# Four K/V tiles of the second layer moved from the first route into the start of the second attention, with the list inversions earlier among the remaining tiles

## The chip, the core and the metric

The kernel runs on one core of a Trainium2 chip. A core has TensorE (PE: matrix products and transposes, into PSUM), VectorE (DVE), ScalarE (ACT), GpSimd (POOL) and SyncE (SP, which here only issues DMA transfers). The engines run their own instruction lists and wait for each other through semaphores. The metric is the device time of one execution in microseconds (us), as the median of several runs.

## The reference

Two layers, each a cross attention and a mixture of experts, on 16 tiles of 128 tokens with 256 features, all in float32:

```python
x = x + L0_xattn(layernorm(x), ctx, ctx, bias, bias, ...)   # 16 heads of 16, biases from outside
x = x + L0_ffn(layernorm(x))                                # 14 experts, hidden 512, top 2
x = x + L1_xattn(layernorm(x), ctx, ctx, mask)              # own Wq, Wk, Wv, Wo, the same ctx
x = x + L1_ffn(layernorm(x))                                # shared expert + 8 experts, hidden 1024, top 2
# in L1_xattn:  k = ctx @ Wk.T ;  v = ctx @ Wv.T
```

Keys and values of the second layer depend on `ctx` alone (`ctx_1024`, 16 tiles of 128 x 256), and on nothing that the first layer computes. So they can be made at any time before the second attention reads them.

## The kernel before, in words

`build` runs the phases one after the other, with a barrier of all engines after each (`end_phase`, L69): setup, first attention, **first route** (`route_and_project`, L1467), **first experts** (`experts`, L1712), **second attention** (`attention1`, L745), then the second route with the shared expert, and the second experts. Within a phase each engine has its own list, written out by hand; every wait is a `wait_ge` on a semaphore. An engine that waits holds all that stands behind it in its list.

**First route.** Two things run side by side. VectorE works out which slot of 128 rows each token goes to (`route_slots`), and then the list of tokens of each slot: for each of 8 chunks it makes two masks (`mark_places` L1411, `mark_slots` L1421, two buffers each, so that the masks of chunk n wait for inversion n - 2), TensorE multiplies them (`invert_places`, L1432, 8 products of 45 columns each, an inversion), and after the eighth VectorE turns the sum into the lists `src` and `dst` (`slot_rows`, L1440 to L1450). GpSimd waits for the lists and starts two gathers of rows (`gather_first`, L1459, and L1455). Beside that, TensorE makes K and V of the second layer, tile by tile: transposes of the context (`turn`, L1537), then 8 products for K (L1546) and 4 for V (L1549); ScalarE copies the transposed context (`ctx_out`, L1512) and the result (`kv_out`, L1519). SP loads the context four tiles ahead (L1496), stores K and V to a DRAM tensor `keys_values` (L1505), and loads one expert's first weights (512 KB, L1264) in each of its first 14 turns. TensorE's order: tile b's projection, then the transposes for tile b + 2, and, for b from 9 to 12, two inversions:

```python
if 9 <= b < 9 + len(place_chunks(r)) // 2:
    for n in (2 * (b - 9), 2 * (b - 9) + 1):
        invert_places(pe, r, n, T, place_ready, slot_ready, inverted)
```

**First experts.** TensorE transposes two gathered tiles of rows (L1807), VectorE copies them (L1916), waits for all expert weights (L1940) and copies the first expert's weights to `wp` (L1924); then TensorE goes through 45 slots of 128 rows (L1844 up, L1854 down). SP has no work in this phase for the first layer.

**Second attention.** For each tile: GpSimd and VectorE combine the experts' outputs with the tokens and normalize (fetch of `y` L813, L1094 to L1106, L848 to L873); TensorE transposes the normalized tile (`bring`, L907), projects the queries (L914), makes the scores (L928) into the four banks `S`, transposes E in four groups (`turn_e`, L939), multiplies by V (L949), and projects out. ScalarE evacuates these (L1032, L1038, L1053) and makes the exps (L1046), VectorE the minima (L1113). ScalarE starts with the load of its table (L1026). SP loads K of a tile in 8 pieces (L830) and V in one (L834), in the order tile 0's K and V, fetch of y for tile 4, tile 1's K and V, fetch for tile 5 and so on; before the first of them it waits until all 16 tiles of `keys_values` are stored (L823).

Of the kernel before, what the change touches and what calls it, by code (L numbers as in the profile page):

```python
# [28 lines left out]
CHUNK = 4  # L29
AHEAD = 4  # L30
ON_DVE = 10
LOAD_ORDER = (0, 10, 1, 2, 11, 3, 4, 12, 5, 6, 13, 7, 14, 8, 9, 15)
# [21 lines left out]
def build(nc, a, out):  # L54

    with ExitStack() as top:
# [38 lines left out]
        c["yg"] = nc.dram_tensor("token_outputs", (TOPK * B * P + max_slots(14) * P, D), F32, kind="Internal").ap()  # L95
        c["kv_stored"] = [nc.alloc_semaphore(f"kv_stored{i}") for i in range(2)]
        c["hn_stored"] = [nc.alloc_semaphore(f"hn_stored{layer}") for layer in range(2)]

        moe0 = Moe(0, 14, 512, a["L0_ffn_w1"], a["L0_ffn_w2"], a["L0_ffn_b2"], ACT.Gelu)
        moe1 = Moe(1, 8, 1024, a["L1_ffn_Wfc"], a["L1_ffn_Wproj"], a["L1_ffn_bproj"], ACT.Gelu_apprx_tanh)  # L100
        with ExitStack() as keep:
# [15 lines left out]
            with ExitStack() as held:  # L117
                weights = expert_w2(nc, alloc(held), moe0)
                attention0(nc, sem, alloc, a, c, weights, moe0)
                end_phase()  # L120
                expert_w1(alloc(held), moe0, weights)
                route_and_project(nc, sem, alloc, a, c, moe0, routing, weights)
                end_phase()
                experts(nc, sem, alloc, c, moe0, routing, weights)
                end_phase()
# [619 lines left out]
def attention1(nc, sem, alloc, a, c, routing, shared, moe):  # L745

    E = moe.E
    with ExitStack() as stack:
# [26 lines left out]

        S, TE, O, IN, Y = bank[0:4], bank[4], bank[5], bank[6], bank[7]
        wq, wo = c["WT"][:, 4], c["WT"][:, 7]
        scale = HD ** -0.5  # L780
# [8 lines left out]
        in_done, xT_ready, q_done, q_ready = sem("in_done"), sem("xT_ready"), sem("q_done"), sem("q_ready")  # L789
        s_done = sem("s_done")  # L790
        mn_ready, e_ready, et_done, eT_ready, o_done = (
            [sem(f"{name}{g}") for g in groups] for name in ("mn_ready", "e_ready", "et_done", "eT_ready", "o_done"))
# [16 lines left out]
        def _(sp):  # L809
# [12 lines left out]
            for i in two:  # L822
                sp.wait_ge(c["kv_stored"][i], 16 * (B // 2))  # L823
            for b in range(B):
                par = b % 2
                if b >= 2:
                    sp.wait_ge(s_done, b - 1)
# [70 lines left out]
        @block.tensor  # L898
        def _(pe):
            def bring(b):  # L900
                pe.wait_ge(xn_ready, b + 1)
                if b >= 4:
                    pe.wait_ge(hT_ready, b - 3)
                elif b >= 1:
                    pe.wait_ge(q_ready, b)
                for i in range(DC):
                    last = pe.transpose(IN[:, i * P:(i + 1) * P], xn[b % 2][:, i * P:(i + 1) * P], c["ident"][:])  # L907
                last.then_inc(in_done, 1)
# [9 lines left out]
            def scores(b):  # L918
                par = b % 2
                pe.wait_ge(q_ready, b + 1)  # L920
                pe.wait_ge(k_loaded[par], 16 * 8 * (b // 2 + 1))
                if b >= 1:
                    for g in groups:
# [61 lines left out]
            def logits(b):  # L985
# [7 lines left out]
                last.then_inc(lg_done, 1)  # L993

            for b in range(-1, B + 3):
                if has(b):
# [27 lines left out]
        @block.scalar  # L1024
        def _(act):
            act.activation(warm[:], c["mhalf"][:, 0:1], ACT.Exp)  # L1026

            def in_out(b):
# [20 lines left out]
            def et_out(b, g):  # L1049
                act.wait_ge(et_done[g], b + 1)  # L1050
                if b >= 1:
                    act.wait_ge(o_done[g], b)
                act.activation(ET[:, HG * g:HG * g + HG].rearrange("p h t -> p (h t)"), TE[:], ACT.Copy  # L1053
                               ).then_inc(eT_ready[g], 1)
# [35 lines left out]
        def _(dve):  # L1090
# [26 lines left out]
            def et_out(b):  # L1117
                g = NG - 1
                dve.wait_ge(et_done[g], b + 1)
                if b >= 1:  # L1120
                    dve.wait_ge(o_done[g], b)
                dve.tensor_copy(ET[:, HG * g:HG * g + HG].rearrange("p h t -> p (h t)"), TE[:]).then_inc(eT_ready[g], 1)

# [343 lines left out]
def route_and_project(nc, sem, alloc, a, c, moe, routing, weights):  # L1467

    with ExitStack() as stack:
        sb = alloc(stack)  # L1470
        two = range(2)
        r = route_buffers(sb, moe, weights)
# [19 lines left out]
        def _(sp):  # L1492
# [4 lines left out]
            for b in range(4):  # L1497
                load_ctx(b)
            for b in range(B):
                if b < moe.E:  # L1500
                    load_w1(sp, moe, weights, b)
                if b + 4 < B:
                    load_ctx(b + 4)
                sp.wait_ge(kv_ready, b + 1)
                sp.dma_start(c["kv"][b], kv_sb[b % 2][:]).then_inc(kv_stored[b % 2], 16)  # L1505
        @block.scalar
        def _(act):
# [16 lines left out]
            ctx_out(1)  # L1524
            for b in range(B):
                kv_out(b)
                if b + 2 < B:
                    ctx_out(b + 2)

        @block.tensor  # L1530
        def _(pe):
# [22 lines left out]
            turn(1)  # L1554
            for b in range(B):
                project(b)
                if b == 0:
                    route_ranks(pe, c, moe, r, R, both_ready, ranks_done)
                if b + 2 < B:
                    turn(b + 2)  # L1560
                if 9 <= b < 9 + len(place_chunks(r)) // 2:
                    for n in (2 * (b - 9), 2 * (b - 9) + 1):
                        invert_places(pe, r, n, T, place_ready, slot_ready, inverted)

# [146 lines left out]

def experts(nc, sem, alloc, c, moe, routing, weights, shared=None, out=None):  # L1712

# [6 lines left out]
    with ExitStack() as stack:  # L1720
# [32 lines left out]
        @block.sync  # L1753
        def _(sp):
            if out is not None:
                for i in two:
# [207 lines left out]


def token_rows(rows, b):

# [25 lines left out]
```

## Time and profile before

| what | us |
|---|---|
| median of 3 runs (1013.17 to 1015.44) | 1013.5 |
| the profiled execution's own time | 1014.64 |
| its span in the profile | 1012.9 |
| last matmul of the first attention to first of the route | 198.25 to 201.65 |
| first route, TensorE's first transpose to the experts' first | 201.65 to 249.88 |
| first experts, to the entry of the second attention | 249.88 to 427.34 |
| second attention, to the next phase's first transpose | 427.34 to 580.77 |

All times in the timelines are from the start of the span of this one profiled execution. A timeline row has the start, the duration, the engine, the line and operation, what is written and read, the number of instructions merged in it, and in brackets how long the engine had been idle before and what released it. Matmuls are pipelined, so rows of TensorE overlap a little. PEclk is TensorE's granted clock as a share of 2.4 GHz: 0.5 is the lower level, 1.2 GHz.

### The profile page before, as it was taken

The page shows a single profiled execution, that of the slowest core. Times are in us where ns is not written, and L with a number is a line of the kernel's source. Part 1 is how long each engine was busy: PE and PEld are TensorE (multiplying, and loading weights), DVE is VectorE, ACT ScalarE, POOL GpSimd, SP SyncE. Part 2 cuts the span into 40 slices and gives each one's busy share as a digit, 9 for nine tenths or more (in the row PEclk, how much of TensorE's full clock was granted, in tenths as well). Part 3 has the DMA queues.
Part 4 walks back from the last instruction along what each step waited for, and adds up shares of the span by engine and source line. Part 5 has one row for each costly group of instructions (what it writes and reads, how often), then busy time and mean ns, then how long its engine had stood idle before and what let it go on. Part 6 is the DMA issues. An engine that isn't in the chain of part 4 may idle for free. (4 is left out here: it accounts for less than half of the span.)

```text
span 1012.9 us, 25302 instructions
## 1 busy us (share of the span) xinstructions
PE 927.1 (92%) x7420; PEld 833.0 (82%) x7421; DVE 493.1 (49%) x2085; ACT 504.0 (50%) x1434; POOL 412.5 (41%) x534
## 2 busy tenths in 40 slices
PE   2799999688999999669999799998999999999993
PEld 2588888477999999647788599997999999999993
DVE  3588878654333343259999562212332323232315
ACT  2487778332333344259999453343434344343433
POOL 1877787301455555445665240001333333232314
PEclk9799999899999999869999799999999999999997
DMA  5866564187122222235221099000110111111107
GB/s 180 273 190 209 179 197 147 39 295 245 53 72 70 70 68 71 70 88 174 87 73 53 19 377 329 2 11 17 33 40 31 38 35 36 36 36 36 36 17 254
DMA packets 101322, 108.54 MB, mean 107 GB/s; under 512 B 9064, under 2 KB 87546, under 8 KB 100986
## 3 DMA queue, kind: packets, MB, share of 16 engines
q1 hardware_dynamic: 92272, 85.15, 26.1%
q0 software_dynamic: 8064, 22.03, 6.7%
q8 instruction: 40, 0.66, 0.3%
q10 hardware_dynamic: 906, 0.37, 0.1%
q14 instruction: 40, 0.33, 0.1%
HBM read 86.02 MB, written 21.50 MB: 106 GB/s over the span
## 5 line engine op out<-in xcount | busy, mean ns | idle before, releaser
L1844 PEld LDWEIGHTS experts_bank<-xT,wp 128*128 128x128 f32 x1968 | 236.4, 195 | 8.7 <-issue 4.6
L1844 PE MATMUL experts_bank<-xT,wp 128*128 128x128 f32 x1968 | 237.2, 278 | 4.0 <-DVE wp L1924 4.0
L1895 ACT ACTIVATE Hn<-experts_bank,vecT 128x128 f32<-128x128 f32 x312 | 114.3, 367 | 168.1 <-PE experts_bank L1844 146.5
L1776 POOL DMA_INDIRECT token_outputs<-yb,dst x84 | 95.1, 1132 | 215.2 <-DVE yb L1936 215.2
L1455 POOL DMA_INDIRECT rows<-token_rows,src x84 | 90.5, 1077 | 220.2 <-DVE dst L1450 119.4
L1854 PE MATMUL experts_bank<-w,Hn 128*128 x624 | 142.8, 382 | 0.0
L1936 DVE TENSOR_TENSOR yb<-experts_bank,b 128x256 f32<-128x256 f32 x84 | 35.7, 425 | 211.1 <-PE experts_bank L1854 211.1
L1924 DVE COPY wp<-w 128x1024 f32 x123 | 87.5, 712 | 96.7 <-PE experts_bank L1844 95.5
L1854 PEld LDWEIGHTS experts_bank<-w,Hn 128*128 128x128 f32 x624 | 115.4, 190 | 15.9 <-issue 0.2
L1895 ACT ACTIVATE hid<-experts_bank,vecT 128x128 f32<-128x128 f32 x180 | 65.6, 367 | 102.8 <-PE experts_bank L1854 77.6
L1854 PE MATMUL experts_bank<-w,hid 128*128 x360 | 85.0, 379 | 0.0
L1046 ACT ACTIVATE E<-U,mn 128x128 f32<-128x128 f32 x256 | 79.6, 392 | 3.2 <-DVE mn L1113 3.2
L596 ACT ACTIVATE E<-U,mn 128x128 f32<-128x128 f32 x256 | 79.8, 399 | 0.0
L383 POOL TENSOR_TENSOR fs<-fs,amb 128x1024 f32<-128x1024 f32 x32 | 75.7, 2367 | 0.3 <-DMA fs<-in_fside_Bx16xSxS_dram 0.3
L1854 PEld LDWEIGHTS experts_bank<-w,hid 128*128 128x128 f32 x360 | 65.0, 190 | 7.0
L1679 ACT ACTIVATE hid<-shared_bank,vecT 128x128 f32<-128x128 f32 x112 | 41.0, 367 | 56.8 <-PE shared_bank L1638 49.8
L1113 DVE CUSTOM_DVE_ANT_0 U<-attn_bank,M 128x128 f32<-128x128 f32 x256 | 57.8, 287 | 7.8 <-PE attn_bank L928 7.6
L665 DVE CUSTOM_DVE_ANT_0 U<-attn_bank,fs 128x128 f32<-128x128 f32 x256 | 57.5, 285 | 6.3 <-PE attn_bank L470 6.1
L1638 PE MATMUL shared_bank<-xT,w_shared 128*128 128x128 f32 x448 | 54.1, 281 | 0.0
L1638 PEld LDWEIGHTS shared_bank<-xT,w_shared 128*128 128x128 f32 x448 | 52.8, 196 | 0.2
L1647 PE MATMUL shared_bank<-w_shared,hid 128*128 128x256 f32 x224 | 50.5, 379 | 0.0
L1647 PEld LDWEIGHTS shared_bank<-w_shared,hid 128*128 128x128 f32 x224 | 41.5, 190 | 5.1
(266 smaller groups left out, 1461.6 us busy)
## 6 DMA issues: line engine op xcount, KB each, us to landing
fs<-in_fside_Bx16xSxS_dram SPq DMA_DIRECT2D x32, 512.0 KB, 4.4
w<-in_L_ffn_w_dram SPq DMA_DIRECT2D x28, 512.0 KB
w<-in_L_ffn_Wfc_dram SPq DMA_DIRECT2D x8, 1024.0 KB, 13.8
w<-in_L_ffn_Wproj_dram SPq DMA_DIRECT2D x8, 1024.0 KB, 12.6
ctx<-in_ctx_dram SPq DMA_DIRECT2D x32, 128.0 KB, 4.9
token_rows<-Hn SPq DMA_DIRECT2D x32, 128.0 KB, 3.1
keys_values<-WT SPq DMA_DIRECT2D x16, 256.0 KB, 3.8
y<-token_outputs SPq DMA_DIRECT2D x16, 256.0 KB, 3.2
```

The costliest lines, as they stand in the source:

```text
L383: pool.tensor_tensor(fs[b % 2][:, heads], fs[b % 2][:, heads], bcast(amb[:, b:b + 1], [P, 8, P]), ALU.add).then_inc(bias_ready[half], 1)
L596: last = act.activation(E_[:, h], U[:, h], ACT.Exp, bias=mn[b % 2][:, h:h + 1], scale=-1.0)
L1046: last = act.activation(E_[:, h], U[:, h], ACT.Exp, bias=mn[b % 2][:, h:h + 1], scale=-1.0)
L1113: last = dve.tensor_tensor_reduce(U[:, h], scores_of(h), c["M1"][:], -1.0, BIG, ALU.add, ALU.min, mn[b % 2][:, h:h + 1])
L1455: pool.indirect_dma_start(out=weights["rows"][:, n % 2], out_offset=None, in_=c["hn"], in_offset=bass.IndirectOffsetOnAxis(ap=routing["src ...
L1638: last = pe.matmul(HB[f % 4][:, 0:P], w1[:, i, f * P:(f + 1) * P], xT[n % 2][:, i], start=(i == 0), stop=(i == DC - 1))
L1647: last = pe.matmul(Y[n % 2][:, 0:D], hid[n % 2][:, f], w2[:, f], start=(f == 0), stop=(f == FC - 1))
L1776: pool.indirect_dma_start(out=c["yg"], out_offset=bass.IndirectOffsetOnAxis(ap=routing["dst"][:, n:n + 1].bitcast(U32), axis=0), in_=yb[n ...
L1844: last = pe.matmul(HB[f % 4][:, 0:P], piece[:, i, (f % CF) * P:(f % CF + 1) * P], xT[par][:, i], start=(i == 0), stop=(i == DC - 1))
L1854: last = pe.matmul(Y[par][:, 0:D], hid[par][:, f], weights["w2"][:, bass.ds(e * (FC * D) + f * D, D)], start=(f == 0), stop=(f == FC - 1))
L1895: act.activation(hid[par][:, f], HB[f % 4][:, 0:P], moe.act, bias=bias).then_inc(hid_ready, 1)
L1924: dve.tensor_copy(wp[par if NP == 1 else q][:], of[:, :, q * PIECE:(q + 1) * PIECE]).then_inc(wp_ready, 1)
```

## The change

`LATE = 4`. The first route makes and stores K and V for tiles 0 to 11 only. Its inversions, two after each projection, stand after tiles 8 to 11 instead of 9 to 12. SP's loop still runs over 14 turns, for the 14 weight loads. The context of tiles 12 to 15 is loaded by SP at the start of the first experts phase, into a part of `WT` that is free by then. TensorE makes their K and V at the start of the second attention, ahead of all else in its list, into the score banks `S`; transposed context is kept in `U`, the result in `ET`, buffers of the attention that are free until its first tile gets there. SP stores them after tile 0's loads and the fetch of tile 4, and tile 1's loads follow. Scores of tile 0 wait until the last is evacuated, ScalarE's and VectorE's copies of tile 0's transposed E into `ET` until all stores have landed.

```diff
+LATE = 4
...
-                experts(nc, sem, alloc, c, moe0, routing, weights)
+                experts(nc, sem, alloc, c, moe0, routing, weights, late=a["ctx_1024"])
...  (attention1)
+        late_T = [U[:, 2 * i:2 * i + 2] for i in range(LATE)]
+        late_kv = [ET[:, 4 * i:4 * i + 4].rearrange("p h t -> p (h t)") for i in range(LATE)]
...  (SP)
             for i in two:
-                sp.wait_ge(c["kv_stored"][i], 16 * (B // 2))
+                sp.wait_ge(c["kv_stored"][i], 16 * ((B - LATE + 1 - i) // 2))
             for b in range(B):
                 par = b % 2
+                if b == 1:
+                    for i in range(LATE):
+                        sp.wait_ge(late_kv_ready, i + 1)
+                        sp.dma_start(c["kv"][B - LATE + i], late_kv[i]).then_inc(c["kv_stored"][(B - LATE + i) % 2], 16)
+                if b == B - LATE:
+                    for i in two:
+                        sp.wait_ge(c["kv_stored"][i], 16 * (B // 2))
...  (TensorE)
+            def turn_late(i):
+                if i >= 2:
+                    pe.wait_ge(late_T_ready, i - 1)
+                for ci in range(DC):
+                    last = pe.transpose(S[i % 2][:, ci * P:(ci + 1) * P], late_context(c, i)[:, ci * P:(ci + 1) * P],
+                                        c["ident"][:])
+                last.then_inc(late_turned, 1)
+
+            def project_late(i):
+                pe.wait_ge(late_T_ready, i + 1)
+                if i >= 2:
+                    pe.wait_ge(late_kv_ready, i - 1)
+                to = S[2 + i % 2]
+                for co in range(DC):
+                    for ci in range(DC):
+                        pe.matmul(to[:, co * P:(co + 1) * P], wk[:, ci, co * P:(co + 1) * P], late_T[i][:, ci],
+                                  start=(ci == 0), stop=(ci == DC - 1))
+                for ci in range(DC):
+                    last = pe.matmul(to[:, D:2 * D], late_T[i][:, ci], wv[:, ci], start=(ci == 0), stop=(ci == DC - 1))
+                last.then_inc(late_kv_done, 1)
...  (scores)
-                if b >= 1:
+                if b == 0:
+                    pe.wait_ge(late_kv_ready, LATE)
+                else:
                     for g in groups:
                         pe.wait_ge(mn_ready[g], b)
...
+            pe.wait_ge(c["late_loaded"], 16 * LATE)
+            turn_late(0)
+            turn_late(1)
+            for i in range(LATE):
+                project_late(i)
+                if i + 2 < LATE:
+                    turn_late(i + 2)
             for b in range(-1, B + 3):
...  (ScalarE)
+            def late_T_out(i):
+                act.wait_ge(late_turned, i + 1)
+                act.activation(late_T[i].rearrange("p c t -> p (c t)"), S[i % 2][:, 0:D], ACT.Copy).then_inc(late_T_ready, 1)
+
+            def late_out(i):
+                act.wait_ge(late_kv_done, i + 1)
+                act.activation(late_kv[i], S[2 + i % 2][:], ACT.Copy).then_inc(late_kv_ready, 1)
+
             act.activation(warm[:], c["mhalf"][:, 0:1], ACT.Exp)
+            late_T_out(0)
+            late_T_out(1)
+            for i in range(LATE):
+                late_out(i)
+                if i + 2 < LATE:
+                    late_T_out(i + 2)
...  (et_out, on ScalarE and on VectorE)
                 if b >= 1:
                     act.wait_ge(o_done[g], b)
+                else:
+                    for i in two:
+                        act.wait_ge(c["kv_stored"][i], 16 * (B // 2))
...  (route_and_project, N = B - LATE; SP)
-            for b in range(B):
+            for b in range(max(N, moe.E)):
                 if b < moe.E:
                     load_w1(sp, moe, weights, b)
-                if b + 4 < B:
+                if b + 4 < N:
                     load_ctx(b + 4)
-                sp.wait_ge(kv_ready, b + 1)
-                sp.dma_start(c["kv"][b], kv_sb[b % 2][:]).then_inc(kv_stored[b % 2], 16)
+                if b < N:
+                    sp.wait_ge(kv_ready, b + 1)
+                    sp.dma_start(c["kv"][b], kv_sb[b % 2][:]).then_inc(kv_stored[b % 2], 16)
...  (TensorE; ScalarE's loop is cut to N in the same way)
-            for b in range(B):
+            chunks = len(place_chunks(r))
+            for b in range(N):
                 project(b)
                 if b == 0:
                     route_ranks(pe, c, moe, r, R, both_ready, ranks_done)
-                if b + 2 < B:
+                if b + 2 < N:
                     turn(b + 2)
-                if 9 <= b < 9 + len(place_chunks(r)) // 2:
-                    for n in (2 * (b - 9), 2 * (b - 9) + 1):
-                        invert_places(pe, r, n, T, place_ready, slot_ready, inverted)
+                first = chunks - 2 * (N - b)
+                for n in range(max(first, 0), first + 2):
+                    invert_places(pe, r, n, T, place_ready, slot_ready, inverted)
...  (experts, SP)
+            if late is not None:
+                for i in range(LATE):
+                    sp.dma_start(late_context(c, i), late[B - LATE + i]).then_inc(c["late_loaded"], 16)
...
+def late_context(c, i):
+    return c["WT"][:, 2 + i // 2].rearrange("p c d -> p (c d)")[:, i % 2 * D:(i % 2 + 1) * D]
```

## Rows read from the trace of the kernel before

**Rows 1.** The page: busy time of each engine over the whole span.
```profile
PE 927.1 (92%) x7420; PEld 833.0 (82%) x7421; DVE 493.1 (49%) x2085; ACT 504.0 (50%) x1434; POOL 412.5 (41%) x534
```
**Rows 2.** Timeline of PE, first route and entry of the experts.
```profile
203.28 1.91 PE L1546 MATMUL route_bank<-WT 128*128 128x128 f32 x8
...
206.53 0.54 PE L1314 MATMUL route_bank<-both,before 128*128 128x224 f32 x2
...
207.29 0.38 PE L1537 MATMUL route_bank<-ident,ctx 128*128 128x128 f32 x2
...
209.27 0.38 PE L1537 MATMUL route_bank<-ident,ctx 128*128 128x128 f32 x2
...
226.54 0.44 PE L1537 MATMUL route_bank<-ident,ctx 128*128 128x128 f32 x2 [1.04 <-DMA ctx<-in_ctx_dram]
...
229.11 1.88 PE L1432 MATMUL route_bank<-in_slot,is_place 128*128 128x45 f32 x16
...
240.40 1.88 PE L1432 MATMUL route_bank<-in_slot,is_place 128*128 128x45 f32 x16
...
249.88 0.63 PE L1807 MATMUL experts_bank<-ident,rows 128*128 128x128 f32 x4 [2.03 <-PEq L69]
252.48 6.24 PE L1844 MATMUL experts_bank<-xT,wp 128*128 128x128 f32 x32 [1.97 <-DVE wp L1924]
```
**Rows 3.** Timelines of DVE, POOL and ACT, 230 to 252 us.
```profile
230.14 0.69 DVE L1411 TENSOR_TENSOR is_place<-iota_p,place 128x512 f32<-128x512 f32 x1 [9.98 <-PE route_bank L1432]
...
242.32 0.21 DVE L1440 TENSOR_SCALAR row<-route_bank 128x45 f32<-128x45 f32 x1 [1.65 <-PE route_bank L1432]
...
251.64 1.45 DVE L1924 COPY wp<-w 128x1024 f32 x2 [0.56 <-issue]
...
245.41 0.95 POOL L1455 DMA_INDIRECT rows<-token_rows,src  x1 [0.31 <-issue]
...
247.88 0.60 ACT L1519 ACTIVATE WT<-route_bank 128x512 f32<-128x512 f32 x1 [1.16 <-PE route_bank L1549]
```
**Rows 4.** SP's last weight load; all weight loads (L1264) to landing; window 234 to 236.
```profile
241.38 0.43 SPq L1264 DMA_DIRECT2D w<-in_L_ffn_w_dram  x1
...
DMA to landing us min/median/max: 5.1/13.8/15.2
...
234.00:236.00 2.00, 2.00 (x18) 1.95 (x18) 2.00 (x7) 0.00 (x0) 0.00 (x0) 1.00 1.04 374
```
**Rows 5.** The store of K and V (L1505) that SP issued at 244.77.
```profile
DMA to landing us min/median/max: 2.5/2.5/2.5
```
**Rows 6.** Timelines of PE, ACT and SP, second attention.
```profile
435.70 0.69 PE L907 MATMUL attn_bank<-ident,xn 128*128 128x128 f32 x2 [13.04 <-POOL xn L856]
436.86 2.07 PE L914 MATMUL attn_bank<-xT,WT 128*128 128x128 f32 x8 [0.47 <-ACT xT L1032]
439.40 2.09 PE L928 MATMUL attn_bank<-kside,qT 32*128 32x256 f32 x16 [0.47 <-ACT qT L1038]
...
443.86 1.11 PE L939 MATMUL attn_bank<-ident,E 128*128 128x128 f32 x4 [1.75 <-ACT E L1046]
445.30 2.08 PE L914 MATMUL attn_bank<-xT,WT 128*128 128x128 f32 x8 [0.32 <-ACT xT L1032]
...
455.47 1.15 PE L928 MATMUL attn_bank<-kside,qT 32*128 32x256 f32 x16
...
427.34 1.28 ACT L1026 ACT_TABLE_LOAD   x1 [7.64 <-PEq L69]
...
434.31 3.73 SPq L830 DMA_DIRECT2D kside<-keys_values  x8
```
**Rows 7.** Windows (us, five engines busy, PEclk, DMA share, GB/s); one PE row.
```profile
257.50:258.00 0.50, 0.50 (x7) 0.50 (x6) 0.00 (x0) 0.15 (x2) 0.00 (x0) 0.94 0.00 0
448.50:449.00 0.50, 0.50 (x12) 0.42 (x12) 0.00 (x0) 0.50 (x2) 0.42 (x2) 0.79 0.00 0
...
196.07 0.68 PE L525 MATMUL attn_bank<-ident,Hn 128*128 128x128 f32 x2 [1.87 <-POOL Hn L394]
```

More of the change, by code:

```diff
@@ L96, in build @@
         c["kv_stored"] = [nc.alloc_semaphore(f"kv_stored{i}") for i in range(2)]
+        c["late_loaded"] = nc.alloc_semaphore("late_loaded")
         c["hn_stored"] = [nc.alloc_semaphore(f"hn_stored{layer}") for layer in range(2)]
@@ L773, in attention1 @@
         bank = [stack.enter_context(nc.psum_tensor(f"attn1_bank{i}", [P, 512], F32)) for i in range(8)]
+        late_T = [U[:, 2 * i:2 * i + 2] for i in range(LATE)]
+        late_kv = [ET[:, 4 * i:4 * i + 4].rearrange("p h t -> p (h t)") for i in range(LATE)]
         S, TE, O, IN, Y = bank[0:4], bank[4], bank[5], bank[6], bank[7]
-        wq, wo = c["WT"][:, 4], c["WT"][:, 7]
+        wq, wk, wv, wo = (c["WT"][:, 4 + i] for i in range(4))
         scale = HD ** -0.5
@@ L790, in attention1 @@
         s_done = sem("s_done")
+        late_turned, late_T_ready = sem("late_turned"), sem("late_T_ready")
+        late_kv_done, late_kv_ready = sem("late_kv_done"), sem("late_kv_ready")
         mn_ready, e_ready, et_done, eT_ready, o_done = (
@@ L1121, in et_out @@
                     dve.wait_ge(o_done[g], b)
+                else:
+                    for i in two:
+                        dve.wait_ge(c["kv_stored"][i], 16 * (B // 2))
                 dve.tensor_copy(ET[:, HG * g:HG * g + HG].rearrange("p h t -> p (h t)"), TE[:]).then_inc(eT_ready[g], 1)
@@ L1470, in route_and_project @@
         sb = alloc(stack)
-        two = range(2)
+        two, N = range(2), B - LATE
         r = route_buffers(sb, moe, weights)
@@ L1554, in _ @@
             turn(1)
-            for b in range(B):
+            chunks = len(place_chunks(r))
+            for b in range(N):
                 project(b)
@@ L1558, in _ @@
                     route_ranks(pe, c, moe, r, R, both_ready, ranks_done)
-                if b + 2 < B:
+                if b + 2 < N:
                     turn(b + 2)
-                if 9 <= b < 9 + len(place_chunks(r)) // 2:
-                    for n in (2 * (b - 9), 2 * (b - 9) + 1):
-                        invert_places(pe, r, n, T, place_ready, slot_ready, inverted)
+                first = chunks - 2 * (N - b)
+                for n in range(max(first, 0), first + 2):
+                    invert_places(pe, r, n, T, place_ready, slot_ready, inverted)
         @block.gpsimd
@@ L1709, in _, with experts @@
                 add_shared(n)
-def experts(nc, sem, alloc, c, moe, routing, weights, shared=None, out=None):
+def experts(nc, sem, alloc, c, moe, routing, weights, shared=None, out=None, late=None):
     FC, E, n_slots = moe.FC, moe.E, moe.slots
```

## The prediction

> **What bounds the kernel now.** I read the page first: TensorE is busy 92% of the span [rows 1], yet a share says nothing about the two places that the change touches, so I went to the timelines there. Until 248 us the first route is a chain on TensorE: a tile of K and V takes 1.98 us (207.29 to 209.27), one with two inversions 3.76 (229.11 to 240.40 is three of them) [rows 2]. Late in it the last inversions (start 240.40) let VectorE begin the lists at 242.32, and GpSimd's second gather leaves at 245.41 and is issued by 246.36; but ScalarE still evacuates the last K and V until 248.48, and TensorE enters the experts at 249.88 [rows 2, 3]. So the last tiles set the exit, the lists come second, 2.1 us behind. The second attention is the other place: its SP and ScalarE start at 427.34, TensorE's first transpose is at 435.70 after 13.04 us of idleness, waiting for a normalized tile [rows 6]. That leaves a hole of 8.36 us in the phase.
>
> **Route: what goes.** Tiles 12 to 15 leave it (their 4 loads and 4 stores too), and the pairs of inversions go to tiles 8 to 11. The transposes of tile 10 start at 226.54 and are over in 0.27, so the first pair can start at 226.8 instead of 229.11; its masks have long been made (VectorE waited 9.98 us before the next) [rows 2, 3]. A full turn is 3.76, one without transposes 0.3 less: pairs start at 226.8, 230.6, 234.0 and 237.5. The last was at 240.40, so the lists come 2.9 us sooner. The masks of a pair take VectorE about 3.0 us (0.69 and four small ones, twice) and begin 1.03 after the pair before (230.14 against 229.11): ready 4.0 after it, while the second inversion of a pair that wants them is 3.46 + 0.85 after it: cover 0.3 us. GpSimd ends its second gather at 246.36 - 2.9 = 243.5, after ScalarE (tile 11 projected at 237.5, evacuated by 238.3) and SP (below), so it is the new last to arrive. The way through the barrier took at most 249.88 - 248.48 = 1.4, at the least about 1.05, as SP still issues a store behind ScalarE: TensorE enters at 244.7.
>
> **What is late next.** The gathered rows are no longer old when TensorE wants them. The landing of the second gather isn't shown: above, at most 249.88 - 246.36 = 3.5 us from the end of its issue, as TensorE did not wait for it; below, nothing but the entry itself. A store of twice its bytes landed in 2.5 us [rows 5]; I take 2.1: 245.6, the upper end 247.0. Two transposes at the low clock and a copy on VectorE follow, so the copies end at 246.5. Before they ended 0.56 ahead of 251.64, at 251.08; from there the way to TensorE's first expert matmuls is 1.4 (252.48) [rows 2, 3]. After: 247.9. Term: **-4.5 us**, ends -3.2 (rows at 247.0) and -5.2 (no wait at all).
> The wait for all expert weights (L1940) sits there too. SP issued the last load at 241.38, behind the store of tile 12 [rows 4]. After: store of tile 11 at 238.4, the last two loads at 238.8 and 239.2. They and the store are 1.3 MB, at the 374 GB/s of the full queue [rows 4] 3.5 us, so landed by about 243.5; wanted at 247. The view puts 5.1, 13.8 and 15.2 us (least, median, most) to landing on these loads [rows 4], which for the last cannot be, since its weights were free for use at 251.64, 10.3 after issue. It stays as a bound and makes the slower rival. The Trainium skill ("DMA: Bandwidth & Descriptors", Queues, rings and completion order) has each engine consume a ring's descriptors in order; by that the last load was in when the store issued behind it at 244.77 had landed 2.5 later [rows 5], 5.9 after its own issue, and the slower rival falls.
>
> **Experts.** Four loads of 128 KB go on SP, which has nothing else there and waits for nothing: no cost. The clock was low from 252.48 to 257.5, 5.0 us, where in the attention it rose 3.4 us (445.30 to 448.7) into unbroken work [rows 2, 6, 7]. TensorE will again have been idle, so it is low again, for 3.4 to 5.0 us; at about half speed that is worth 0 to -0.7; I take **-0.3**.
>
> **Second attention: what comes.** TensorE gets the 4 tiles, in its order ahead of the first transpose. Their first transposes can go at once, but ScalarE loads its table first (1.28) and, with one small activation behind it, is free 1.5 after entry [rows 6]; with its copy of 0.4 the first projection starts 2.0 after entry. At the full clock the work is 3 turns of 1.98 and a last of 1.75 = 7.7 us. The clock is low at entry (two transposes 0.69 at 435.70, against 0.38 at 207.29 [rows 2, 6]) and rises R = 3.4 to 5.0 into the work. The low first tile of the route took 3.25 (203.28 to 206.53) against 1.75, 1.86 times as long, so R costs 0.46 R, 1.6 to 2.3. The late work ends 11.3 to 12.0 after entry where the hole has 8.36: TensorE is **2.9 to 3.6 late**, and ScalarE's evacuation of the last tile, ahead of the first normalized one in its order and ahead of the scores of tile 0, adds 0.2.
> But TensorE is then warm. The transpose (0.69), the queries (2.07) and the scores (2.09) of tile 0 all ran at the low clock; scores take 1.15 when it is full [rows 6]. By that ratio the three shrink by 0.3, 0.9 and 0.9: -2.1. The first minima come 1.0 to 1.7 late; I take **+1.3**. From there ScalarE and VectorE carry the attention without slack, so a late start stays to its end.
> The waits that are new: SP's stores of the late tiles stand behind tile 0's loads and one fetch, ready 7 us after entry (434.31 [rows 6]); the last waits for ScalarE until 12 to 13, issued by 13.4, landed by 16 with 2.5 us. ScalarE's first copy of turned E waits for them, with its exps of the third group behind it; it comes after the transposes that stood at 443.86, 16.5 after entry [rows 6], and come later now: cover 2 us. Tile 1's K, 8 loads of 3.73 together at 434.31 before, is now issued from 13.4 to 17.2, landed by 19 to 20. Tile 1's queries were made at 445.30, 18.0 after entry, its scores follow 2.9 later, all of it later now: cover 2 us. Tile 1's V and the fetch of y for tile 5 slip by some 6 us and are wanted later than that. If such a cover is gone, each us of it is a us of the attention. I cost them at nothing.
>
> **Sum** -4.5 - 0.3 + 1.3 = -3.5 us. The profiled execution took 1014.64 (span 1012.9), 1.1 above the median of 1013.5: it would take 1011.1, and the median 1010.0.
>
> **Rivals.**
> *The clock stays high* after the scores of tile 0. My forecast has it fall again: some 2 us without work follow there (minima, then E), and after 1.87 us of idleness TensorE came back low at 196.07, 0.68 for two transposes [rows 7]. If it stays high, the queries (0.9) of tile 1 and ScalarE's waits for transposes shrink, 1.0 in all: 1009.0; with the other terms at good ends 1007.2. For it: queries and scores, 2 us of work, come right before the pause. Chance 0.17. The Trainium skill ("TensorE: Matmul & The Clock Gate", PE-mode transpose) says that transposes do not count as activity; as only transposes follow the scores for some 4 us, by that rule the clock falls, this rival is out and 1010.0 stands. No row here settles it: ahead of the rise at 448.7 transposes and projections were mixed.
> *The lists or the rows are late*: the rows land at 247.0, or the masks miss their 0.3 us of cover, and the late work is at its upper end: -3.2 + 1.7 = -1.5, 1012.0. For it: the queue is full of weights when the gathers are issued; against it: fewer bytes than before. Chance 0.13.
> *The last weights decide*, the slower one: at 13.8 us after 239.2 they land at 253.0 and hold VectorE at L1940, TensorE until 253.9: +1.4, with the attention's 1.3 in all +2.7, 1016.2. It becomes a loss when they land later than 250.3 or 11.1 after issue, as 0.9 lead to the first matmul and 1.3 has to be paid back. Against it: the 10.3 and the bytes. Chance 0.06.
> My forecast has the rest, 0.64.
>
> **Numbers.** 0.2% (2.0 us) is about what a measurement of this kernel can tell from no change. Forecast and first rival are faster by more, 0.81, less 0.03 where the forecast's ends meet: 0.78. Same: the second rival and most of those hundredths, 0.15. Slower: 0.07. The range reaches from 1007.2 to 1012.6, past the second rival, and leaves out the third and mishaps in the rest.
>
> **What would show it.** Right: TensorE's first transposes of the experts at about 244.7 and its first expert matmuls at 247.9, GpSimd last into the barrier; the attention entered at about 422.5, the first late projection 2.0 after that, the granted clock up 3.4 to 5.0 into it, the first normalized tile transposed 11.3 to 12.0 after entry instead of 8.36, the minima at 15.5 instead of 14.2. Wrong: VectorE's wait before the first copy of weights put down to DMA; a gap between pairs of inversions; the clock low through all late tiles, which would cost 2 us more; scores of tile 1 that wait for K; ScalarE's first copy of E that waits for DMA.

## The result, and the profile after

The changed kernel is faster, by half of what was forecast. Over 20 runs each its median is 1012.72 us (1010.05 to 1015.93) against 1014.48 (1012.11 to 1017.44) for the kernel before; the ratio is 0.9983 with a 95% interval of 0.9975 to 0.9992, so 1.7 us less (0.8 to 2.5). A second series of the same two kernels gave 0.9975 (0.9963 to 0.9988), 2.5 us less. The median of the kernel before was 1013.5 in the 3 runs known at first and 1014.48 in 20, so the forecast is best held against the ratio: 3.5 us less was said, which is 0.9965.

The profiled execution of the changed kernel took 1011.22 us with a span of 1009.5, 3.4 less than the span before. That looks like the forecast and isn't: its stretches say what came from the change. All are differences of starts in the timelines of the two profiled executions.

| stretch | before | after | difference |
|---|---|---|---|
| start to the route's first transpose (unchanged code) | 201.65 | 200.64 | -1.0 |
| from there to the first expert matmuls | 50.83 | 47.67 | -3.2 |
| from there to the entry of the second attention | 174.86 | 174.29 | -0.6 |
| entry to the next phase's first transpose | 153.43 | 155.81 | +2.4 |
| the rest of the span (unchanged code) | 432.1 | 431.1 | -1.0 |

2.0 of the 3.4 lie where nothing was changed. The changed stretches give 1.4.

TensorE, first route and entry of the experts, timeline of the changed kernel; the rows answer to [rows 2].

```profile
205.86 0.95 PE L1379 MATMUL route_bank<-both,before 128*128 128x224 f32 x2
...
207.35 0.61 PE L1604 MATMUL route_bank<-ident,ctx 128*128 128x128 f32 x2
...
224.41 0.44 PE L1604 MATMUL route_bank<-ident,ctx 128*128 128x128 f32 x2 [1.77 <-DMA ctx<-in_ctx_dram]
...
226.99 1.88 PE L1497 MATMUL route_bank<-in_slot,is_place 128*128 128x45 f32 x16
...
237.85 1.88 PE L1497 MATMUL route_bank<-in_slot,is_place 128*128 128x45 f32 x16
244.94 1.40 PE L1878 MATMUL experts_bank<-ident,rows 128*128 128x128 f32 x4 [5.21 <-DMA rows<-token_rows,src]
248.31 5.65 PE L1915 MATMUL experts_bank<-xT,wp 128*128 128x128 f32 x32 [1.98 <-DVE wp L1995]
```

VectorE, GpSimd and SP there; they answer to [rows 3, 4].

```profile
239.76 0.21 DVE L1505 TENSOR_SCALAR row<-route_bank 128x45 f32<-128x45 f32 x1 [1.43 <-PE route_bank L1497]
...
247.47 1.44 DVE L1995 COPY wp<-w 128x1024 f32 x2 [0.67 <-issue]
...
242.85 0.95 POOL L1520 DMA_INDIRECT rows<-token_rows,src  x1 [0.30 <-issue]
...
239.04 0.98 SPq L1329 DMA_DIRECT2D w<-in_L_ffn_w_dram  x2
```

The handover is as forecast in kind: the lists begin at 239.76, the second gather is issued by 243.80 (said: 243.5), TensorE's transposes come at 244.94, and their idle time is now put down to the DMA of the gathered rows. These times flatter the forecast, for this execution reached its route 1.0 us sooner. Counted from the route's first transpose, the second gather was said to be issued by 41.9 and was by 43.2, and the first expert matmuls were said for 46.3 and came at 47.7. Of these 1.3 to 1.4 us 1.2 were there when the first inversions began (26.35 against 25.15). 1.1 of them had arisen by the third transposes, which came 6.71 behind the first instead of 5.64: the clock was still low in the last products of tile 0's turn (L1379 took 0.95, before 0.54). Waits for contexts came after that in both kernels, the longest of 1.77 us here; they add up to 2.4 us here and 2.2 before.

The second attention, timelines of TensorE, VectorE and ScalarE; they answer to [rows 6].

```profile
424.42 2.07 PE L930 MATMUL attn_bank<-U,WT 128*128 128x128 f32 x8 [0.87 <-ACT U L1073]
...
428.42 1.66 PE L930 MATMUL attn_bank<-U,WT 128*128 128x128 f32 x8
...
434.51 0.38 PE L943 MATMUL attn_bank<-ident,xn 128*128 128x128 f32 x2
435.64 1.16 PE L950 MATMUL attn_bank<-xT,WT 128*128 128x128 f32 x8 [0.74 <-ACT xT L1091]
437.27 1.15 PE L966 MATMUL attn_bank<-kside,qT 32*128 32x256 f32 x16 [0.47 <-ACT qT L1097]
438.35 0.44 PE L943 MATMUL attn_bank<-ident,xn 128*128 128x128 f32 x2
440.78 1.12 PE L977 MATMUL attn_bank<-ident,E 128*128 128x128 f32 x4 [2.00 <-ACT E L1105]
442.22 2.07 PE L950 MATMUL attn_bank<-xT,WT 128*128 128x128 f32 x8 [0.32 <-ACT xT L1091]
...
445.08 1.94 PE L966 MATMUL attn_bank<-kside,qT 32*128 32x256 f32 x16
...
438.48 0.29 DVE L1175 CUSTOM_DVE_ANT_0 U<-attn_bank,M 128x128 f32<-128x128 f32 x1 [4.79 <-PE attn_bank L966]
...
422.60 1.28 ACT L1079 ACT_TABLE_LOAD   x1 [7.64 <-PEq L70]
```

Windows of the same stretch (us, then busy time of PE, PEld, DVE, ACT and POOL, granted clock, DMA share, GB/s): where the clock rises, falls and rises again.

```profile
429.00:430.00 1.00, 1.00 (x8) 1.00 (x7) 0.93 (x4) 0.11 (x1) 0.36 (x1) 0.66 0.14 35
...
440.00:441.00 1.00, 0.22 (x1) 0.22 (x2) 1.00 (x11) 1.00 (x5) 0.00 (x0) 0.50 0.27 88
...
446.00:447.00 1.00, 1.00 (x13) 0.42 (x8) 0.00 (x0) 0.94 (x4) 0.94 (x2) 0.63 0.74 234
```

Entry is at 422.60. The first late projection starts 1.8 after it, the clock is up at 7.1, the first normalized tile is transposed at 11.9 (8.4 before), the minima begin at 15.9 (14.2 before). Then TensorE has 2.0 us without work, the clock falls at 17.3 and is up again only at 24.1, as tile 1's scores end. Nothing there waits for DMA.

### The profile page after: what moved, and what is told of

Read it like the earlier page. It is cut to its first block and busy times, and to the rows that moved or that the text cites. A ratio compares the mean times of both kernels' runs of the same rounds, so it can differ in the third digit from the quotient of the medians.

```text
span 1009.5 us, 25293 instructions
## 1 busy us (share of the span) xinstructions
PE 927.5 (92%) x7420; PEld 832.9 (83%) x7421; DVE 493.1 (49%) x2085; ACT 504.9 (50%) x1434; POOL 412.3 (41%) x534
## 3 DMA queue, kind: packets, MB, share of 16 engines
q1 hardware_dynamic: 92272, 85.15, 26.4%
```

## The experiments

In the table at the end of this section every run has its ratio or single time, and the same stretches. "Route" is from the route's first transpose to the first expert matmuls, "to entry" from the route's first transpose to the entry of the second attention.

**The changed kernel again.**

> The changed kernel once more, for a second profile and more times. Theory A (the forecast's terms were mis-sized: the route gives 3.2 to 3.9 us and the second attention takes back 2.0 to 2.4): again 1.2 to 2.4 us faster than before, in the profile 47.7 us from the route's first transpose to the first expert matmuls (before 50.8) and 155.8 from the entry of the second attention to the next phase (before 153.4). Theory B (the terms hold, -4.8 and +1.3, and the first profile was luck of clock and context loads): 46.3 and 154.7, and 3.5 faster.

Ratio 0.9975 (0.9963 to 0.9988); route 48.30, attention 156.12. The attention's 156 is no luck of one profile; the route's gain moved by 0.6.

**The late work left out.** The changed kernel without `turn_late`, `project_late`, their copies and stores and the waits on them; for the last four tiles the attention reads the K and V of tiles 8 to 11.

```diff
-            turn_late(0)
-            turn_late(1)
-            for i in range(LATE):
-                project_late(i)
...
+                kb = b if b < B - LATE else b - LATE
```

> The changed kernel without the making of the late K and V in the second attention; tiles 12 to 15 read the K and V of tiles 8 to 11, so its output is another, with all other work in place. It isolates the route's gain. Theory A: 3.5 to 4.0 us faster than before and the attention at 153.4 as before. Theory B: 4.8 faster. The difference to the changed kernel is the price of the late work: A 2.0 to 2.4, B 1.3.

Ratio 0.9976 (0.9962 to 0.9989), no faster than the changed kernel, while in the profile the attention was back at 153.49. Times and profile spoke against each other, so it was run once more.

> The changed kernel without its late work once more (its output is another, as tiles 12 to 15 read the K and V of tiles 8 to 11): the first time the profile had the stretches up to the second route 4.8 us shorter than before, the times only 2.4 (0.9962 to 0.9989). Theory A (route and experts give 4.0, late work takes 1.8): 3.5 to 4.5 us faster in the times. If the times say 2.4 again, the late work costs nothing in them and the profile's attention is no measure.

Ratio 0.9956 (0.9941 to 0.9971), 4.5 us less than before; attention 153.81. The two series together lie between: the route's side is worth 2.4 to 4.5 us in the times, 4.8 to 5.0 in the profiles. That the late work costs something is read from the attention in the profiles; the first series of times doesn't tell this kernel from the changed one. Nor is it a clean "before" for the clock: in its two profiles the clock was up from 13.6 and 13.9 to 17.0 and 17.4 after entry and then down until 23.8 and 24.2, where the kernel before had it low until 21.4. The scores of tile 15 begin 130.5 and 130.8 after entry (129.4 before), and the phase ends 23.0 behind them (24.0 before), so its 153.5 and 153.8 agree with 153.43 by two differences that cancel.

**Inversions sooner, alone.** The kernel before with `if 8 <= b < 8 + len(place_chunks(r)) // 2` in place of 9.

> The kernel before with only its pairs of inversions one tile sooner (tiles 8 to 11), all 16 tiles of K and V in the route. Both theories: no change (within 0.5 us), as K and V of the last tiles set the exit. If the lists set it, about 2 us faster.

Ratio 1.0004 (0.9992 to 1.0016). The first inversions came 25.6 after the route's first transpose instead of 27.5, the first expert matmuls at 51.4: the last K and V set the exit, as said.

**Two late tiles, pairs from tile 7.**

```diff
-LATE = 4
+LATE = 2
...
-                first = chunks - 2 * (N - b)
+                first = 2 * (b - 7) if 7 <= b < 7 + chunks // 2 else -2
```

> Two late tiles instead of four, and the pairs of inversions after tiles 7 to 10. If lists and last K and V leave together about 3.5 to 4.5 us sooner than before (lists done near 238, tile 13 evacuated near 244) and the late work (3.2 low + 1.8 = about 5 to 6.5 us from 2.0 after entry) ends within the hole of 8.4: 4 to 5 us faster than before, attention within 0.5 us of 153.4. If the late work's cost is not its overhang but the new waits and stores: attention still 1 us or more longer.

Ratio 0.9953 (0.9931 to 0.9976), 4.8 us less. Two late tiles end as the hole ends, and the first minima begin 12.2 after entry, 2.0 sooner than in the kernel before. That is the warm TensorE of the forecast (-2.1), measured without its overhang.

**Four late tiles, pairs from tile 7.** The same second edit with `LATE = 4`.

> The changed kernel with its pairs of inversions after tiles 7 to 10 instead of 8 to 11. Theory A (lists and gathers set the exit): lists and gathers 1.7 to 2.0 us sooner, first expert matmuls 45.5 to 46.5 us after the route's first transpose instead of 47.7 and 48.3, and 1.5 us faster than the changed kernel. Rival C (the burst of the last weights sets when rows can be used): lists sooner but first expert matmuls no more than 0.7 sooner.

The second gather was issued 3.1 us sooner, and the first expert matmuls came no sooner: 47.87. The ratio, 0.9990 (0.9976 to 1.0004), doesn't tell this kernel from the one before. Timelines of VectorE, TensorE, GpSimd and SP of this run:

```profile
247.17 0.42 DVE L1987 COPY xT<-experts_bank 128x256 f32<-128x256 f32 x1 [3.29 <-PE experts_bank L1878]
...
242.73 0.69 PE L1878 MATMUL experts_bank<-ident,rows 128*128 128x128 f32 x2 [3.71 <-DMA rows<-token_rows,src]
246.45 0.69 PE L1878 MATMUL experts_bank<-ident,rows 128*128 128x128 f32 x2 [3.03 <-DMA rows<-token_rows,src]
...
240.32 0.95 POOL L1520 DMA_INDIRECT rows<-token_rows,src  x1 [0.32 <-issue]
...
240.05 0.98 SPq L1329 DMA_DIRECT2D w<-in_L_ffn_w_dram  x2
```

The rows of the second gather, issued by 241.27, were waited for until 246.45, 5.2 us. SP issued two weight loads at 240.05 to 241.03, beside that gather, and the four contexts behind the entry, from 242.02. Which of the two was in the way was then tried one by one.

**Contexts held; weights early.** The first puts `sp.wait_ge(xT_done, 2)` ahead of the late contexts' loads, the second issues the loads of weights 12 and 13 in SP's first two turns of the route:

```diff
-            for b in range(max(N, moe.E)):
+            for b in range(N):
                 if b < moe.E:
                     load_w1(sp, moe, weights, b)
+                if b < moe.E - N:
+                    load_w1(sp, moe, weights, N + b)
```

> Four late tiles, pairs from tile 7 as in the run that kept 47.9 us to the first expert matmuls, with the late contexts alone held back behind the experts' first transposes. If the contexts kept the second gather's rows (5.1 us from the end of its issue to their transposes): 3 us or less, first expert matmuls at 45 to 46. If the weights did: unchanged, 47 to 48.

> The same with the last two weight loads alone issued early, the late contexts as in the changed kernel. If the weights kept the rows: 3 us or less from the second gather's issue to their transposes, first expert matmuls at 44 to 45.5. If the contexts did: 47 to 48.

With the contexts held, TensorE's second transposes start at 245.94, 4.6 after the end of the second gather's issue (241.31), route 47.23. With the weights early:

```profile
241.21 0.44 PE L1880 MATMUL experts_bank<-ident,rows 128*128 128x128 f32 x2 [3.46 <-DMA rows<-token_rows,src]
241.97 0.44 PE L1880 MATMUL experts_bank<-ident,rows 128*128 128x128 f32 x2 [0.32 <-DMA rows<-token_rows,src]
...
239.05 0.95 POOL L1520 DMA_INDIRECT rows<-token_rows,src  x1 [0.31 <-POOLq L1534]
```

Rows usable 2.0 us after the gather's issue (240.00 to 241.97), route 43.64. So the weights were the most of it, and the contexts at most 0.6: of the 4.2 us between 47.87 and 43.64, 3.2 are rows that came sooner behind their issue, and 0.8 are inversions that began sooner (22.2 against 23.0). (A profile each, no ratio.) The same edit on the changed kernel as it stands did little:

> The changed kernel with the weight loads 12 and 13 issued in SP's first two turns of the route instead of behind its last store. Rival C (their burst delays the gathered rows): the first expert transposes start by 2.0 us after the end of the first gather's issue instead of 2.4 and 3.3, and first expert matmuls 0.5 to 1 sooner after the second gather. But the context loads are then late: the first pair of inversions may start 1 to 3 us later than 26.3 after the route's first transpose.

Route 47.78: the rows of the two gathers were used 1.9 and 1.8 us after their issue. In the changed kernel the second gather's were used 1.8 us behind its issue in one profile and 2.5 in the other, so with lists that late the burst cost up to 0.7 us there. The first inversions came at 26.5, where the changed kernel had 26.3 and 26.4.

**The pause filled.** The changed kernel with 16 transposes without use after the first transposes of tile 1.

```diff
+                if b == 0:
+                    for k in range(16):
+                        pe.transpose(Y[:, k % 4 * P:(k % 4 + 1) * P], c["ident"][:], c["ident"][:])
                 if has(b):
                     turn_e(b, 0)
```

> The changed kernel with 16 transposes without use (1.8 us at the full clock) put on TensorE into its pause after tile 0's scores. Theory A (0.5 to 0.7 us of the attention's loss is the clock that falls in that pause and rises only behind tile 1's scores): clock stays high from 7 us after entry, E of tile 1 starts 1.5 to 2.5 us sooner than 25.5 and 25.9 after entry, attention 154 to 154.8 instead of 155.8 and 156.1. If the rule that transposes are no activity holds, or the pause isn't the cause: the clock falls all the same near 17.5 and the attention stays within 0.3 of 155.8.

> The changed kernel with the pause after tile 0's scores filled, now timed. If the clock that falls there is worth what the one profile showed (attention 152.9 instead of 155.3 in the mean of four): 1.5 to 2.8 us faster than the changed kernel, 3.5 to 5 faster than before, clock high from 8 us after entry again. If that profile was luck: as the changed kernel, 2.0 to 2.4 faster than before.

Attention 152.94 and 152.97, against 155.6 in the mean of six profiles with four late tiles and no fill (154.7 to 156.1); timed, the ratio is 0.9944 (0.9930 to 0.9959), 5.7 us less than before and so some 3 to 4 less than the changed kernel. TensorE in the second of these runs, from its timeline:

```profile
440.88 0.44 PE L943 MATMUL attn_bank<-ident,xn 128*128 128x128 f32 x2
441.15 1.91 PE L1060 MATMUL attn_bank<-ident 128*128 128x128 f32 x16
443.32 0.66 PE L977 MATMUL attn_bank<-ident,E 128*128 128x128 f32 x4 [0.26 <-ACT E L1108]
...
446.67 1.15 PE L966 MATMUL attn_bank<-kside,qT 32*128 32x256 f32 x16 [0.32 <-ACT qT L1100]
```

The scores of tile 1 take 1.15 instead of 1.94, and E of tile 1 is begun 23.9 after entry instead of 25.5. Of the 2.6 us, 1.5 lie in the opening tiles: the scores of tile 15 begin 130.4 and 130.2 us after entry, where the six unfilled profiles have 131.1 to 132.3 (mean 131.8) and the kernel before 129.4. So the clock makes some 1.5 of the 2.3 us that the opening lost. The other 1.1 lie behind tile 15's scores: 22.5 and 22.8 us to the end of the phase against 23.6 to 24.0, with the clock falling at 151.2 and 150.7 after entry instead of 146.7 to 147.7. No run ties that part to the fill: with three late tiles, filled too (below), this end took 24.0.

When the clock falls matters as much as that it does. It fell at 17.3 to 18.0 after entry, in the pause, in four of the six unfilled profiles (attention 155.8 to 156.1), and only at 20.4 and 20.5, two us behind the pause, in the other two (154.7 both); it was up again at 23.8 to 24.8 in all.

**The hole filled, in the kernel before**, and hole and pause together. 44 transposes at the head of TensorE's list, for the second run also the 16 above.

> The kernel before with 44 transposes without use at the start of TensorE's list in the second attention, in its hole of 8.4 us. If a warm TensorE is worth what the forecast took (2.1 us up to the first minima): clock up within 5 to 7.5 us of entry, first minima at 12.0 to 12.6 after entry instead of 14.2, attention about 1 to 1.5 shorter than 153.4. If transposes are no activity: clock stays low, the transposes end 9.4 after entry, minima at 15.2 and the attention 1 us longer.

> The kernel before with nothing moved: 44 transposes without use in the hole of the second attention and 16 in the pause after tile 0's scores. If the loss there is the clock alone (the hole only lowers it for what follows): clock high from 4.5 us after entry on, first minima at 12.1 to 12.8, attention 149 to 150.5 instead of 153.4, 3 to 4.5 us faster than before. If filling works only together with the late tiles: no more than 1.7 faster (what the hole alone gave in the profile).

Windows (columns as above) and a row of TensorE's timeline with the hole filled:

```profile
426.69 7.13 PE L996 MATMUL attn_bank<-ident 128*128 128x128 f32 x44 [4.74 <-PEq L69]
...
430.00:431.00 1.00, 1.00 (x7) 1.00 (x6) 0.96 (x3) 0.00 (x0) 0.49 (x1) 0.50 0.80 203
431.00:432.00 1.00, 1.00 (x10) 1.00 (x9) 0.38 (x2) 0.00 (x0) 0.85 (x2) 0.96 0.80 265
```

Transposes alone, and nothing else on TensorE, brought the clock up 4.4 us after they began. With the hole filled the minima begin at 12.8 instead of 14.2 after entry and the attention takes 151.75; the clock fell again at 11.3. The scores of tile 15 begin 0.7 sooner than before and the end behind them is 0.9 shorter, so half of the 1.7 us is again that end; the one time, 1014.18, shows no gain. With both filled the attention takes 149.87 (2.4 and 1.2 us of the 3.6), and the kernel, with none of the change in it, has a ratio to the one before of 0.9947 (0.9929 to 0.9966), 5.4 us less. In this run the clock still dropped between hole and pause, and scores of tile 0 ran low (2.09).

**Put together.**

> Two late tiles, pairs of inversions after tiles 7 to 10, and the pause filled. Two late tiles fit the hole, so only the fill's gain comes on top of the 4.8 us of the run without it: 5 to 7 us faster than before, attention 150 to 151.5 instead of 152.2. If the fall of the clock matters only together with four late tiles: as without the fill.

> Four late tiles, pairs from tile 7 (lists 3 us sooner), the last two weight loads early, the late contexts loaded only behind the experts' first transposes, the pause filled. If what held the rows back with pairs from 7 (second gather issued by 241.3, its transposes at 246.5) was the traffic of weights and late contexts: rows usable 2 to 2.5 us after the gather's issue, first expert matmuls 45 to 46 us after the route's first transpose instead of 47.9, and 5.5 to 7 us faster than before. If it was not: 47.5 to 48 again and 4 faster.

> Three late tiles with pairs from tile 7, last weights early, late contexts held, pause filled. K and V of tile 12 then leave the route about 1.8 us after those of tile 11: first expert matmuls 44.5 to 46 after the route's first transpose (four late: 43.8; two late, without the two edits on transfers: 48.6), the attention 151 (four: 153.0, two: 149.1). If both trade one for one: 8 to 9 us faster than before, as with two and with four.

All three beat both kernels: 0.9918 (0.9901 to 0.9935), 0.9918 (0.9898 to 0.9937) and 0.9909 (0.9889 to 0.9929), 8.3 to 9.2 us less than before. With three late tiles one weight load still sits at the end of SP's queue (issued 240.41), the second gather's rows come late again (transposes at 245.17, 3.5 after the issue) and the route takes 46.7; the attention 151.0. The three can't be told apart by their intervals.

| kernel | ratio or time | route | to entry | attention |
|---|---|---|---|---|
| before | | 50.83 | 225.69 | 153.43 |
| changed | 0.9983 | 47.67 | 221.96 | 155.81 |
| changed, again | 0.9975 | 48.30 | 223.00 | 156.12 |
| late work left out | 0.9976, 0.9956 | 46.90, 46.34 | 220.84, 220.66 | 153.49, 153.81 |
| inversions sooner alone | 1.0004 | 51.43 | 226.62 | 153.76 |
| 2 late, pairs from 7 | 0.9953 | 48.69 | 222.68 | 152.18 |
| 4 late, pairs from 7 | 0.9990 (0.9976 to 1.0004) | 47.87 | 221.77 | 154.68 |
| same, contexts held | one run, 1011.60 | 47.23 | 221.70 | 155.94 |
| same, weights early | one run, 1007.40 | 43.64 | 218.52 | 156.09 |
| changed, weights early | one run, 1013.93 | 47.78 | 221.84 | 154.69 |
| changed, pause filled | one run 1008.16, 0.9944 | 46.73, 46.88 | 221.65, 221.37 | 152.94, 152.97 |
| before, hole filled | one run, 1014.18 | 51.15 | 226.09 | 151.75 |
| before, hole and pause | 0.9947 | 52.70 | 226.95 | 149.87 |
| 2 late, pairs from 7, pause | 0.9918 | 48.63 | 222.42 | 149.11 |
| 4 late, all edits | 0.9918 | 43.78 | 218.76 | 153.01 |
| 3 late, all edits | 0.9909 | 46.68 | 222.20 | 151.03 |

## Why the prediction was half right

**The likeliest case was the right one in kind.** K and V set the exit, the lists and gathers take their place, and the second attention pays part of it back, with no wait for DMA in it. The slower rival (the last weights hold VectorE at L1940 until 253) did not come: VectorE copied weights at 247.47 with 0.67 of idleness put down to issue. What failed is the size, -3.5 against -1.7 and -2.5.

**Route and experts: -4.5 - 0.3.** In this one pair of profiles -3.2 - 0.6: the inversions began 1.2 us later than forecast, most of it lost to the low clock in tile 0's turn, and the clock rose 3.9 us into the experts' matmuls instead of 5.1. Over the profiles whose route is the same code the term holds: from the route's first transpose to the entry 226.2 in the mean of three before (225.69, 226.09, 226.95) and 221.6 in the mean of six after (220.66 to 223.00), -4.7. Its steps hold worse. The forecast took the start of the first pair from one profile as it stood; it was 24.6 to 26.4 after the first transpose in the six, with the clock in tile 0 and with the waits for contexts. The cover of the weights, 3.5 us, was counted for their landing alone. They do land in time, but rows gathered beside their burst come late: the first gather's were waited for until 2.4 us from the end of its issue in one profile and 3.3 in the other, where they were used by 1.9 with the weights early, and pairs from tile 7 showed the full price, 3.2 us of route. That the queue is full of weights at the gathers stood among the reasons for the second rival, and should have been in the forecast.

**The attention: +1.3.** Measured +2.4 in the first pair and +1.9 in the means: 155.6 of six profiles with four late tiles, unfilled, against 153.6 of four with none (two of them without the late work). This is the term that failed, in two steps. First, "R = 3.4 to 5.0", the time into the work at which the clock rises, was too short: it rose 6.7 to 7.8 us after entry, 4.9 to 6.0 into the work. In all profiles with four late tiles the first normalized tile was transposed at 11.75 to 12.3 and the minima began at 15.7 to 16.3, +1.5 to +2.0 instead of +1.0 to +1.7. Second, the forecast had the clock fall in the pause after tile 0's scores and put no cost on it, as if it then were as it had been before. But before it rose at 21.4 after entry, in the scores of tile 1 (1.39), and now at 24.1 and 24.6, as they end (1.94 and 2.07). E of tile 1 begins 2.2 and 2.6 us later than before, when the first minima were only 1.7 and 1.9 later. The filled pause shows the price of that clock in the opening tiles, 1.5 us.

**The rivals.** By its number the second rival came true, -1.5 us with lists and late work both late, and in part by what it says: in the first pair the lists were 1.3 us late and the late work ended near its upper end, 11.9 after entry. (Its sum leaves out the experts' -0.3.) Its causes did not: the masks' cover held, and the second gather's rows were used 1.8 us after its issue, where 2.1 was said and 3.5 was the rival's. The first rival, the clock that stays high, priced at 1.0 us, didn't come by itself in any of the six unfilled profiles. The filled pause puts it at 1.5, more than its price, since the later pieces of tiles 0 and 1 on ScalarE wait for TensorE too. The trace of before held the means to see this: the hole and the pause are paid for after they end.

**Luck.** The profiled execution took 1011.22 us where 1011.1 was said. The changed stretches gave 1.4 us of that and code that nobody touched gave 2.0.

**Left open.** The stretches of the profiles say -4.7 + 1.9 = -2.8, the times -1.7 and -2.5; -2.8 lies within the interval of the second series and just outside that of the first (0.8 to 2.5). Four late tiles with pairs from 7 show the same (-2.7 in the stretches against the profile before, 1.0 less in the times), and so does the late work left out: 2.4 and 4.5 less in the times where the profiles say about 5. Where the rest goes isn't known. The unchanged code behind the second attention took from 430.1 to 434.0 us over all profiles, so a single profile's total can't say.

Whether the masks' cover of 0.3 us was ever missed: no. VectorE waited 0.54 us for an inversion before the last pair of masks, and pairs of inversions followed without a gap.

## What to carry to other kernels

Count the price of an idle TensorE behind the gap, not in it: a hole that another engine's chain makes costs nothing by itself, and then everything on TensorE at half speed until the clock is back. Work without use in two gaps (60 transposes) bought more (5.4 us in the times, 3.6 of them in the attention of its profile) than moving real work did (1.7 to 2.5), and both together with the transfers put right 8 to 9. And when a phase's exit is moved forward, look at what is still in the DMA queues at the new exit: the transfers that had been old become the ones that are waited for, behind whatever burst was issued last.

## What the runs showed of the hardware

Transposes alone bring the clock up: 44 of them, with nothing else on TensorE for 4.7 us before, had the granted clock at 0.96 to 1.0, the upper of its two levels (2.4 GHz), within 5 us of their start. And 16 of them kept it there through the pause after tile 0's scores, where in each of the six unfilled profiles it fell in the pause or up to two us behind it, 17.3 to 20.5 us after entry. The Trainium skill ("TensorE: Matmul & The Clock Gate", PE-mode transpose) says that transposes don't engage the full clock; these runs disagree, at least for the transposes of 128x128 in f32 that this kernel makes, which the profile lists as MATMUL.

A gather of 128 rows of 1 KB was usable 2.0 us after the end of its issue when SP had issued the last weight load over 3 us before it, and 5.2 us after it when SP issued two weight loads of 512 KB beside it (241.27 to 246.45, loads at 240.05 to 241.03).

The barrier's way was shorter than taken: from the end of GpSimd's issue at 243.80 to ScalarE's next instruction at 244.38 are 0.6 us, where 1.05 to 1.4 had been read off the kernel before.
